# A transformer tail rewritten as one pipeline of 128-token blocks, and two existing norm pipelines re-ordered, on one Trainium2 core

## The chip, the core and the metric

The kernel is one program on one NeuronCore of a Trainium2 chip. The metric is the device time of one execution in microseconds. The engines are named as in the profile: PE multiplies matrices (PEld loads its stationary operand), DVE, ACT and POOL are the vector, scalar and general engines, SP issues the transfers to and from HBM. Each runs its own instruction stream; they meet only at semaphores.

## What is computed

Two layers on 1024 tokens of width 512. Each of the four blocks (attention, quantised SwiGLU, attention, mixture of experts) is wrapped the same way. Between two blocks two norms therefore meet: the one that closes a block and the one that opens the next.

```
x = x + layernorm(attention0(layernorm(x)))
x = x + layernorm(swiglu(layernorm(x)))          # 4-bit weights
x = x + layernorm(attention1(layernorm(x)))
x = x + layernorm(mixture(layernorm(x)))
# mixture: logits = x @ W_router.T (8 experts), softmax, the two best, renormalised -> w
#          h = x @ lora_A.T (8 experts x rank 16)
#          out = x @ W_base.T + b_base + 2 * (h * w) @ lora_B.T
```

All large products are made from float32 split into a high and a low part of a rounded format (`..h`, `..l`), three matmuls for one: high by high, high by low, low by high (`three`, `products`).

## The kernel before

The 1024 tokens are eight blocks of 128 (`TB = 8`), a block being a tile of 128 partitions x 512. Everything is static code; the order in which a function writes an engine's instructions is that engine's order.

**`class Seam`** joins two blocks of the network, as a pipeline over the token blocks. It stands in the stage `s1` (`finish_layer0`: output projection of attention 0, then norm, residual, norm, transpose) and at the end of the stage `f0` (`swiglu`), which this text calls the second seam. Per token block it does: statistics of the block's output (DVE), square root (ACT `root`), reciprocal and normalisation into `x_new` (DVE), addition of the residual `x_in` (POOL), statistics of `x_new` (DVE), root (ACT), reciprocal and shift (DVE), the second normalisation `xn` (ACT), four transposes (PE), the rounded high part `xh` (ACT) and the low part `xl` (DVE). Step s of `vector` serves block s in its first half, block s-1 in its second norm, and block s-2 in the low part; the low part of block s-2 stands last in the step.

**`seam`** is the older form, over halves of four token blocks with all engines taking turns. It stands twice in the tail: as `s3` after attention 1 (norm, residual, norm, transposes), and as `s4`, the last norm and residual. Between them lies **`lora_mixture`** (stage `m`): PE transposes the weights of the mixture, which lie in HBM as the reference has them, ACT and DVE split them; PE makes the router logits and h for all tokens, then the eight blocks of the base product (12 matmuls and a plain float32 bias matmul each) in `core.banks`, ACT copies them to `acc`; DVE chooses the experts for all tokens in 14 steps meanwhile; at the end come the products of the experts and DVE's additions. A stage ends with a barrier of all engines.

What touches the change: in `Seam` the waits `x_ready`, `rooted`, `hi`, `xn_ready`; in the tail the whole of `s3`, `m` and `s4`. Line 379 is `products`, line 372 the transposes of `Seam.tensor`, line 1759 the transposes of the one-hot tables that `s1` makes beside its projections, line 364 the low part, line 1963 the additions of the last hidden tile in the second seam.

## Time and profile before

| | |
|---|---|
| time, median of 3 runs (lowest, highest) | 1895.56 us (1895.49, 1896.5) |
| profiled execution: its time, its span | 1898.52 us, 1896.8 us |
| mean granted TensorE clock | 0.952 of 2.4 GHz |
| busy: PE, PEld, DVE, ACT, POOL | 1698.3, 1323.8, 1057.6, 797.5, 643.2 us |
| bytes read from HBM, written | 53.75 MB, 13.63 MB |

The span runs from the first to the last instruction; the time of an execution is a little longer. Busy shares are means over stages that are bound by different things, so the rows further down are taken stage by stage.

### The profile page before, as it was taken

What the parts mean: (1) busy time and instruction counts of PE and PEld (TensorE: products, weight loads), DVE (VectorE), ACT (ScalarE), POOL (GpSimd) and SP (SyncE); (2) the same over time, 40 slices, a digit from 0 to 9 for tenths busy, and PEclk for the clock granted to TensorE, in tenths of its full rate; (3) what the DMA queues carried; (4) which work ended last, traced back from release to release, by engine and by line L of the source; (5) the groups of instructions that cost most, each with busy time, mean ns of one, the idle gap of its engine ahead of it and who ended that gap; (6) DMA issues with size and microseconds to landing.
All of it is one profiled execution on the core that took longest, in us unless ns stands there. A gap on an engine that the chain in (4) does not pass through costs nothing. (4 is left out here: it accounts for less than half of the span.)

```text
span 1896.8 us, 28103 instructions
## 1 busy us (share of the span) xinstructions
PE 1698.3 (90%) x8922; PEld 1323.8 (70%) x8922; DVE 1057.6 (56%) x2304; ACT 797.5 (42%) x1764; POOL 643.2 (34%) x622
## 2 busy tenths in 40 slices
PE   4979999866999947899999999999999999999575
PEld 3845555454777735788888888888888888888453
DVE  3467777374555563555555555646455555556644
ACT  3137777732222232544433534444444445344241
POOL 3023222243333322443433633543434435324301
PEclk9979999977999977999999999999999999999888
DMA  3631211022112011000000000010000000000212
GB/s 112 139 57 42 36 20 19 2 91 67 34 44 75 4 61 45 7 24 29 22 6 28 22 6 28 22 33 6 22 28 22 6 28 22 17 0 12 79 45 89
DMA packets 69897, 68.63 MB, mean 36 GB/s; under 512 B 10549, under 2 KB 47047, under 8 KB 69818
## 3 DMA queue, kind: packets, MB, share of 16 engines
q1 hardware_dynamic: 69832, 67.82, 13.2%
q8 instruction: 34, 0.56, 0.1%
q14 instruction: 31, 0.25, 0.0%
HBM read 53.75 MB, written 13.63 MB: 36 GB/s over the span
## 5 line engine op out<-in xcount | busy, mean ns | idle before, releaser
L1177 POOL TENSOR_TENSOR a_probs<-a_probs,a_rinv 128x128 f32<-128x128 f32 (+7 forms) x256 | 285.6, 1147 | 596.6 <-DVE a_rinv L1369 596.6
L1386 DVE TENSOR_TENSOR a_pt_l<-bank,a_pt_h 128x256 fp32r<-128x256 f32 (+1 forms) x448 | 219.9, 499 | 384.6 <-ACT a_pt_h L1288 378.7
L1288 ACT ACTIVATE a_pt_h<-bank 128x256 fp32r<-128x256 f32 (+1 forms) x448 | 199.0, 445 | 535.0 <-PE bank L1526 533.8
L1330 DVE CUSTOM_DVE_ANT_0 a_probs<-slot,mask 128x1024 f32<-128x1024 f32 (+7 forms) x256 | 192.0, 753 | 57.6 <-PE slot L379 54.4
L1526 PE MATMUL bank<-ident,a_probs 128*128 128x128 f32 x1152 | 205.3, 278 | 15.5 <-DVE a_pt_l L1386 8.3
L828 DVE CUSTOM_DVE_ANT_0 a_junk<-slot,mask 128x128 f32<-128x128 f32 (+7 forms) x256 | 180.9, 752 | 59.2 <-PE slot L850 57.9
L1251 ACT ACTIVATE a_probs<-a_probs,a_low 128x1024 f32<-128x1024 f32 (+7 forms) x256 | 197.7, 777 | 19.3 <-DVE a_low L1330 16.0
L812 ACT ACTIVATE a_pt<-bank 128x512 f32<-128x512 f32 (+3 forms) x384 | 161.4, 499 | 56.8 <-PE bank L877 54.4
L1526 PEld LDWEIGHTS bank<-ident,a_probs 128*128 128x128 f32 x1152 | 142.9, 142 | 55.9 <-DVE a_pt_l L1386 23.5
L379 PE MATMUL bank<-a_pt_h,a_vh 128*128 128x256 f32 (+1 forms) x448 | 178.3, 398 | 0.0
L379 PE MATMUL slot<-a_kh,a_qh 128*128 128x512 f32 (+3 forms) x384 | 133.7, 348 | 12.7 <-DVE a_vt L1342 5.5
L379 PE MATMUL bank<-a_pt_h,a_vl 128*128 128x256 f32 (+1 forms) x448 | 143.6, 321 | 0.0
L379 PE MATMUL bank<-a_pt_l,a_vh 128*128 128x256 f32 (+1 forms) x448 | 143.5, 320 | 0.0
L379 PE MATMUL slot<-a_kh,a_ql 128*128 128x512 f32 (+3 forms) x384 | 133.5, 348 | 0.0
L379 PE MATMUL slot<-a_kl,a_qh 128*128 128x512 f32 (+3 forms) x384 | 132.9, 346 | 0.0
L379 PE MATMUL slot<-xh,a_wqh 128*128 128x512 f32 x256 | 102.7, 401 | 0.0
L379 PE MATMUL slot<-a_wo_h,a_at_h 128*128 128x512 f32 x256 | 100.9, 394 | 1.5 <-DVE a_at_l L1375 1.5
L379 PE MATMUL slot<-xl,a_wqh 128*128 128x512 f32 x256 | 100.7, 393 | 0.0
L379 PE MATMUL slot<-xh,a_wql 128*128 128x512 f32 x256 | 100.7, 393 | 0.0
L379 PE MATMUL slot<-a_wo_h,a_at_l 128*128 128x512 f32 x256 | 100.3, 392 | 0.0
L379 PE MATMUL slot<-a_wo_l,a_at_h 128*128 128x512 f32 x256 | 100.0, 391 | 0.0
L379 PEld LDWEIGHTS slot<-a_kh,a_qh 128*128 128x128 f32 x384 | 72.4, 189 | 27.9 <-DVE a_vt L1342 6.9
(286 smaller groups left out, 3610.2 us busy)
## 6 DMA issues: line engine op xcount, KB each, us to landing
wq_raw<-in_L_attn_w_q SPq DMA_DIRECT2D x32, 256.0 KB, 6.1
a_wo_raw<-in_L_attn_w_o SPq DMA_DIRECT2D x32, 256.0 KB
f_raw<-in_L_ffn_qweight_gu SPq DMA_DIRECT2D x80, 64.0 KB, 2.2
s_x_in<-x_after SPq DMA_DIRECT2D x4, 1024.0 KB, 5.6
a_q_stack<-q_parts SPq DMA_DIRECT2D x30, 128.0 KB
f_raw<-in_L_ffn_qweight_down SPq DMA_DIRECT2D x10, 256.0 KB, 3.3
q_first<-q_parts SPq DMA_DIRECT2D x18, 128.0 KB, 4.3
acc<-in_L_attn_resid SPq DMA_DIRECT2D x2, 1024.0 KB, 5.6
```

The source lines that it names most:

```text
L379: mm = pe.matmul(out, w, m, start=start and n == 0, stop=stop and n == len(pairs) - 1)
L812: act.activation(pt[n % PT][:, j, 0:w], ring_bank(it)[:, 0:w], ACT.Exp, scale=-1.0).then_inc(ring_free, 1)
L828: dve.tensor_tensor_reduce(junk[:, s_home[n][0] * HALF:s_home[n][0] * HALF + w], score_bank(n, 0, w), mask[:, T - w:T], 1.0, 3e38, ALU.add ...
L1177: pool.tensor_tensor(block_of(u, b), block_of(u, b), rinv[:, u % NB, b:b + 1].to_broadcast([P, width(u, b)]), ALU.mult).then_inc(norm_done, 1)
L1251: act.activation(block_of(u, b), block_of(u, b), ACT.Exp, bias=low[:, i, b:b + 1], scale=-1.0, accum_out=sums[:, i, b:b + 1]).then_inc(exp ...
L1288: act.activation(pt_h[:, n % 4, c:HALF], tbank[n % 2][:, c:HALF], ACT.Copy).then_inc(pt_hi, 1)
L1330: dve.tensor_tensor_reduce(block_of(u, b), slot_of(n)[:, 0:w], mask[:, T - w:T], 1.0, 3e38, ALU.add, ALU.min, low[:, i, b:b + 1]).then_inc ...
L1386: dve.tensor_tensor(pt_l[:, n % 4, c:HALF], tbank[n % 2][:, c:HALF], pt_h[:, n % 4, c:HALF].bitcast(F32), ALU.subtract).then_inc(pt_lo, 1)
L1526: t = pe.transpose(tbank[n % 2][:, b * P:(b + 1) * P], block_of(u, b)[:, kb * P:(kb + 1) * P], ident[:, :])
```

## The change

1. **Seam, both places.** The statistics of the second norm are no longer taken a step later but at the end of the same step. DVE makes y = out * rstd + x in one instruction (`y`), the constant shift of the first norm is added on POOL (`x`, only for the residual that is stored), and the second norm works on y directly, since a constant per token doesn't change it. The low part moves to block s-3 and to the middle of the step; ACT's second root moves to the step's end. There are `TB + 3` steps. The residual comes in and goes out through one buffer `x`.
2. **Tail.** `s3`, `m` and `s4` become `finish_layer1`, one stage. Its front is a `Seam` on `acc` that keeps the new x in SBUF (`keep`); the router and h are one product of 136 columns per token block (`hidden`), the base product and the experts' product of a block accumulate in one PSUM bank (`base`, `experts`), the choice of experts runs in two rounds of four blocks, and the last norm reads PSUM. The bias is two rounded one-row matmuls.
3. **Weights.** The host hands the mixture's weights over transposed and joined (`m_weights` 512 x 648, `m_up` 128 x 512); the transposes of weights go.

The diff, cut to its core (leading blanks of each piece taken off):

```diff
 def load(self, sp, b):
-    if b >= self.RING:
-        sp.wait_ge(self.x_ready, b - self.RING + 1)
-    sp.dma_start(self.x_in[:, b % self.RING, :], self.src[b]).then_inc(self.x_loaded[b % self.RING], 16)
+    r = b % self.RING
+    if b >= self.RING and self.keep is None:
+        sp.wait_ge(self.stored[r], 16 * (b // self.RING))
+    elif b >= self.RING:
+        sp.wait_ge(self.y_ready, b - self.RING + 1)
+    sp.dma_start(self.x[:, r, :], self.src[b]).then_inc(self.x_loaded[r], 16)
...
 for b in range(TB):
-    if b + self.RING < TB:
-        self.load(sp, b + self.RING)
     sp.wait_ge(self.x_ready, b + 1)
-    sp.dma_start(self.dst[b], self.x_new[:, b % self.RING, :]).then_inc(self.stored[b % self.RING], 16)
+    sp.dma_start(self.dst[b], self.x[:, b % self.RING, :]).then_inc(self.stored[b % self.RING], 16)
+    if b and b - 1 + self.RING < TB:
...
 def gpsimd(self, pool, b):
     r = b % self.RING
-    pool.wait_ge(self.x_loaded[r], 16 * (b // self.RING + 1))
-    pool.wait_ge(self.normed, b + 1)
-    pool.tensor_tensor(self.x_new[:, r, :], self.x_new[:, r, :], self.x_in[:, r, :], ALU.add).then_inc(self.x_ready, 1)
+    pool.wait_ge(self.y_ready, b + 1)
+    pool.wait_ge(self.shifted[0], b + 1)
+    to = self.x[:, r, :] if self.keep is None else self.keep[:, b, :]
+    pool.tensor_tensor(to, self.y[:, r, :], self.shift[0][:, b:b + 1].to_broadcast([P, D]),
...
-if not last and 0 <= s - 1 < TB:
-    self.root(act, 1, s - 1)
 if last:
     return
...
     act.wait_ge(self.turned, b + 1)
     act.activation(self.turned_to[0][:, :, b * P:(b + 1) * P], self.turn_banks[b % 2][:, :].rearrange("p (k t) -> p k t", k=KT),
                    ACT.Copy).then_inc(self.hi, 1)
+if s < TB:
+    self.root(act, 1, s)
...
 def inverse(self, dve, i, b):
     dve.wait_ge(self.rooted[i], b + 1)
     dve.reciprocal(self.rstd[i][:, b:b + 1], self.std[i][:, b:b + 1]).then_inc(self.inverted[i], 1)
+def shift_of(self, dve, i, b):
     dve.wait_ge(self.inverted[i], b + 1)
     dve.scalar_tensor_tensor(self.shift[i][:, b:b + 1], self.mv[i][:, b, 0:1], -1.0, self.rstd[i][:, b:b + 1],
                              ALU.mult, ALU.mult).then_inc(self.shifted[i], 1)
 def vector(self, dve, s):
     last = self.turned_to is None
     if s < TB:
         self.ready(dve, s)
         self.statistics(dve, 0, s, self.out(s))
     if not last and 0 <= s - 1 < TB:
-        dve.wait_ge(self.x_ready, s)
-        self.statistics(dve, 1, s - 1, self.x_new[:, (s - 1) % self.RING, :])
-    if s < TB:
-        dve.wait_ge(self.rooted[0], s + 1)
-        dve.reciprocal(self.rstd[0][:, s:s + 1], self.std[0][:, s:s + 1]).then_inc(self.inverted[0], 1)
-        dve.wait_ge(self.inverted[0], s + 1)
-        if s >= self.RING:
-            dve.wait_ge(self.stored[s % self.RING], 16 * (s // self.RING))
-            if not last:
-                dve.wait_ge(self.xn_ready, s - self.RING + 1)
-        dve.tensor_scalar(self.x_new[:, s % self.RING, :], self.out(s), self.mv[0][:, s, 0:1], self.rstd[0][:, s:s + 1],
-                          ALU.subtract, ALU.mult).then_inc(self.normed, 1)
-    if last:
-        return
-    if 0 <= s - 1 < TB:
         self.inverse(dve, 1, s - 1)
-    b = s - 2
-    if 0 <= b < TB:
+        self.shift_of(dve, 1, s - 1)
+    b = s - 3
+    if not last and 0 <= b < TB:
         dve.wait_ge(self.hi, b + 1)
         cols = slice(b * P, (b + 1) * P)
         dve.tensor_tensor(self.turned_to[1][:, :, cols], self.turn_banks[b % 2][:, :].rearrange("p (k t) -> p k t", k=KT),
                           self.turned_to[0][:, :, cols].bitcast(F32), ALU.subtract).then_inc(self.lo, 1)
+    if s < TB:
+        r = s % self.RING
+        self.inverse(dve, 0, s)
+        dve.wait_ge(self.x_loaded[r], 16 * (s // self.RING + 1))
+        if s >= self.RING:
+            dve.wait_ge(self.x_ready, s - self.RING + 1)
+            if not last:
+                dve.wait_ge(self.xn_ready, s - self.RING + 1)
+        dve.wait_ge(self.inverted[0], s + 1)
+        dve.scalar_tensor_tensor(self.y[:, r, :], self.out(s), self.rstd[0][:, s:s + 1], self.x[:, r, :],
+                                 ALU.mult, ALU.add).then_inc(self.y_ready, 1)
+        self.shift_of(dve, 0, s)
+        if not last:
+            dve.wait_ge(self.y_ready, s + 1)
+            self.statistics(dve, 1, s, self.y[:, r, :])
...
 def project(b):
     pe.wait_ge(at_lo, 4 * (b // 4 + 1))
     if b >= 2:
-        pe.wait_ge(way.normed, b - 1)
+        pe.wait_ge(way.y_ready, b - 1)
...
+def finish_layer1(core, consts, acc, xh, xl, x_src, out, io):
...
+@block.sync
+def _(sp):
+    for b in range(2):
+        way.load(sp, b)
+    sp.dma_start(w_raw[:, :, :], io["m_weights"].rearrange("(k p) n -> p k n", p=P)).then_inc(w_loaded, 16)
+    sp.dma_start(b_raw[:, :], io["m_up"]).then_inc(b_loaded, 16)
+    sp.dma_start(bias[:, :], io["L1_ffn_b_base"].rearrange("(a n) -> a n", a=1)).then_inc(bias_loaded, 16)
+    sp.dma_start(before[:, :, :], io["before"]).then_inc(bias_loaded, 16)
+    for b in range(2, TB):
+        way.load(sp, b)
+    for b in range(TB):
+        sp.wait_ge(o_ready, b + 1)
+        sp.dma_start(dst[b], o[:, b % 4, :]).then_inc(stored[b % 4], 16)
+    for i in range(4):
+        sp.wait_ge(stored[i], 32)
...
+@block.gpsimd
+def _(pool):
+    def low(n):
+        hi, lo, raw = splits[n]
+        pool.wait_ge(w_hi, n + 1)
+        pool.tensor_tensor(lo, raw, hi.bitcast(F32), ALU.subtract).then_inc(w_lo, 1)
...
+def weigh(r):
+    pool.wait_ge(gates_set, r + 1)
+    if r:
+        pool.wait_ge(hg_turned, r)
+    pool.tensor_tensor(hg[:, :, :, :], hs[:, blocks(r), 0:ER].rearrange("p b (e r) -> p b e r", r=RANK),
+                       gated[:, blocks(r), :].unsqueeze(3).to_broadcast([P, ROUND, EXPERTS, RANK]),
+                       ALU.mult).then_inc(hg_set, 1)
+def add(b):
+    pool.wait_ge(normed, b + 1)
+    pool.tensor_tensor(o[:, b % 4, :], o[:, b % 4, :], x2[:, b, :], ALU.add).then_inc(o_ready, 1)
+way.gpsimd(pool, 0)
+for n in range(len(splits)):
+    low(n)
+for b in range(1, TB):
+    way.gpsimd(pool, b)
+pool.wait_ge(way.x_ready, TB)
+weigh(0)
+for b in range(ROUND):
+    add(b)
+weigh(1)
+for b in range(ROUND, TB):
+    add(b)
...
 @block.scalar
 def _(act):
...
+def copy_h(b):
+    act.wait_ge(h_done, b + 1)
+    act.activation(hs[:, b, :], bank_of["h", b][:, 0:NH], ACT.Copy).then_inc(h_copied, 1)
...
+def norm(b):
+    act.wait_ge(shifted, b + 1)
+    if b >= 4:
+        act.wait_ge(stored[b % 4], 16)
+    act.activation(o[:, b % 4, :], out_bank(b), ACT.Identity, scale=rstd[:, b:b + 1],
+                   bias=shift[:, b:b + 1]).then_inc(normed, 1)
+way.scalar(act, 0)
+act.wait_ge(w_loaded, 16)
+for n in range(KT):
+    act.activation(splits[n][0], splits[n][2], ACT.Copy).then_inc(w_hi, 1)
+act.wait_ge(b_loaded, 16)
+act.activation(splits[KT][0], splits[KT][2], ACT.Copy).then_inc(w_hi, 1)
+act.wait_ge(bias_loaded, 32)
+act.activation(splits[KT + 1][0], splits[KT + 1][2], ACT.Copy).then_inc(w_hi, 1)
+act.activation(one_h[:, :], ones[0:1, :], ACT.Copy).then_inc(w_hi, 1)
+for s in range(1, TB):
+    way.scalar(act, s)
+    if s >= 4:
+        copy_h(s - 4)
+exponentials(0)
+way.scalar(act, TB)
+copy_h(4)
+way.scalar(act, TB + 1)
+high(0)
+copy_h(5)
+root(0)
+copy_h(6)
+copy_h(7)
+exponentials(1)
+for b in range(ROUND):
+    norm(b)
+    if b + 1 < ROUND:
+        root(b + 1)
+high(1)
+root(ROUND)
+for b in range(ROUND, TB):
+    if b + 1 < TB:
+        root(b + 1)
+    norm(b)
...
 @block.vector
 def _(dve):
...
+def below(r):
+    rows = hs[:, blocks(r), ER:NH]
+    dve.wait_ge(h_copied, (r + 1) * ROUND)
+    step(dve.tensor_reduce(top[:, blocks(r)], rows, AX.X, ALU.max))
+    dve.tensor_tensor(prob[:, blocks(r), :], rows, top[:, blocks(r)].unsqueeze(2).to_broadcast([P, ROUND, EXPERTS]),
+                      ALU.subtract).then_inc(below_top, 1)
...
+for s in range(TB):
+    way.vector(dve, s)
+dve.wait_ge(bias_loaded, 32)
+below(0)
+way.vector(dve, TB)
+choose(0)
+way.vector(dve, TB + 1)
+way.vector(dve, TB + 2)
+low(0)
+statistics(0)
+below(1)
+for b in range(1, ROUND):
+    statistics(b)
+    inverse(b - 1)
+    if b == 1:
+        choose(1)
+inverse(ROUND - 1)
+low(1)
+for b in range(ROUND, TB):
+    statistics(b)
+    if b > ROUND:
+        inverse(b - 1)
+inverse(TB - 1)
...
+def hidden(b):
+    pe.wait_ge(way.lo, b + 1)
+    n = RING.index(("h", b))
+    if n >= 2:
+        wait_taken(RING[n - 2])
+    products(pe, bank_of["h", b][:, 0:NH], [pr for k in range(KT) for pr in three(
+        *x_of(k, b), wh[:, k, D:NW], wl[:, k, D:NW])]).then_inc(h_done, 1)
...
+def base(b):
     if b >= 4:
...
-products(pe, lora_bank(b), three(hth[:, toks], htl[:, toks], bth[:, :], btl[:, :])).then_inc(outs, 1)
+    pe.wait_ge(normed, b - 3)
+products(pe, out_bank(b), [pr for k in range(KT) for pr in three(*x_of(k, b), wh[:, k, 0:D], wl[:, k, 0:D])],
+         True, False)
+pe.matmul(out_bank(b), one_h[:, :], bias_h[:, :], start=False, stop=False)
+pe.matmul(out_bank(b), one_h[:, :], bias_l[:, :], start=False, stop=False)
...
+def turn_hidden(r):
+    pe.wait_ge(hg_set, r + 1)
+    wait_taken(RING[RING.index(("g", r)) - 2])
+    for a in range(ROUND):
+        t = pe.transpose(bank_of["g", r][:, a * P:(a + 1) * P], hg[:, a, :, :].rearrange("p e r -> p (e r)"), ident[:, :])
+    t.then_inc(hg_turned, 1)
+def experts(b):
+    pe.wait_ge(hg_lo, b // ROUND + 1)
+    products(pe, out_bank(b), three(hth[:, b % ROUND, :], htl[:, b % ROUND, :], bh[:, :], bl[:, :]),
+             False, True).then_inc(out_done, 1)
+for b in range(3):
+    way.tensor(pe, b)
+pe.wait_ge(w_lo, len(splits))
+pe.wait_ge(w_hi, len(splits) + 1)
+for b in range(ROUND):
+    way.tensor(pe, b + 3)
+    hidden(b)
+    base(b)
+way.tensor(pe, 7)
+hidden(4)
+hidden(5)
+turn_hidden(0)
+experts(0)
+experts(1)
+hidden(6)
+experts(2)
+experts(3)
+hidden(7)
+base(4)
+base(5)
+turn_hidden(1)
+base(6)
+base(7)
+for b in range(ROUND, TB):
+    experts(b)
...
-seam(core, "s3", consts, acc, xh, xl, x_scr[1], x_scr[2], True, False, loads)
-lora_mixture(core, consts, acc, xh, xl, inputs)
-seam(core, "s4", consts, acc, xh, xl, x_scr[2], out.rearrange("b t d -> (b t) d"), True, True)
+finish_layer1(core, consts, acc, xh, xl, x_scr[1], out.rearrange("b t d -> (b t) d"), io)
...
+import numpy as np
+down = arrays["L1_ffn_lora_A"].reshape(EXPERTS * RANK, D)
+up = arrays["L1_ffn_lora_B"].transpose(0, 2, 1).reshape(EXPERTS * RANK, D)
+return {"m_weights": np.concatenate([arrays["L1_ffn_W_base"].T, down.T, arrays["L1_ffn_W_router"].T], axis=1),
+        "m_up": np.ascontiguousarray(up)}
```

What stands now on DVE in one step of the seam in `s1` (names: `bank` the projection, `s_small` the small per-token values, `xl` the low part). Before:

```order
L327 BN_STATS s_small<-bank 128x6
L329 BN_AGGR s_small<-s_small 128x2
L327 BN_STATS s_small<-s_x_new 128x6
L329 BN_AGGR s_small<-s_small 128x2
L348 RECIPROCAL s_small<-s_small 128x1
L354 TENSOR_SCALAR s_x_new<-bank,s_small 128x512
L333 RECIPROCAL s_small<-s_small 128x1
L335 SCALAR_TENSOR_TENSOR s_small<-s_small 128x1
L364 TENSOR_TENSOR xl<-bank,xh 128x4x128
```

and in the changed kernel:

```order
L336 BN_STATS s_small<-bank 128x6
L338 BN_AGGR s_small<-s_small 128x2
L342 RECIPROCAL s_small<-s_small 128x1
L346 SCALAR_TENSOR_TENSOR s_small<-s_small 128x1
L362 TENSOR_TENSOR xl<-bank,xh 128x4x128
L342 RECIPROCAL s_small<-s_small 128x1
L373 SCALAR_TENSOR_TENSOR s_y<-bank,s_small,s_x 128x512
L346 SCALAR_TENSOR_TENSOR s_small<-s_small 128x1
L336 BN_STATS s_small<-s_y 128x6
L338 BN_AGGR s_small<-s_small 128x2
```

The low part went from the end of the step to its middle, and the second statistics from the middle to the end; one tiny instruction is new.

ACT at the start of the changed tail (`m_small` the roots of the seam, `m_wh` the high parts of the weights, `m_xn` the normalised block):

```order
L311 ACTIVATE m_small<-m_small,eps 128x1 x2
L2193 ACTIVATE m_wh<-m_w_raw 128x648 x4
L2195 ACTIVATE m_bh<-m_b_raw 128x512
L2197 ACTIVATE m_bias_h<-m_bias 1x512
L2198 ACTIVATE m_one_h<-ones 1x128
L311 ACTIVATE m_small<-m_small,eps 128x1
L325 ACTIVATE m_xn<-m_y,m_small 128x512
```

The splitting of the weights stands ahead of the seam's second step; before, the splits stood behind the whole seam, after PE's transposes.

## Rows read from the trace of the kernel before

**Rows 1.** Busy time by stage of the tail: front seam, mixture, last norm.
```profile
core 0: us, PE busy (x) PEld busy (x) DVE busy (x) ACT busy (x) POOL busy (x), PEclk, DMA share, GB/s
1787.00:1818.50 31.50, 7.81 (x32) 6.29 (x32) 24.63 (x55) 12.46 (x21) 10.54 (x8) 0.57 0.60 185
1818.50:1877.00 58.50, 55.47 (x228) 36.45 (x228) 17.60 (x31) 12.99 (x20) 1.04 (x1) 0.97 0.00 1
1877.00:1896.80 19.80, 0.00 (x0) 0.00 (x0) 13.53 (x30) 1.88 (x3) 5.10 (x4) 0.60 0.58 212
```

**Rows 2.** Timeline of DVE in s1: start, duration, instruction, [idle before].
```profile
410.16 0.70 DVE L327 BATCH_NORM_STATS2 s_small<-bank 128x6 f32<-128x512 f32 x1 [2.05 <-PE bank L379]
...
429.02 0.69 DVE L364 TENSOR_TENSOR xl<-bank,xh 128x512 fp32r<-128x512 f32 x1 [1.36 <-ACT xh L323]
...
433.85 0.69 DVE L364 TENSOR_TENSOR xl<-bank,xh 128x512 fp32r<-128x512 f32 x1 [1.36 <-ACT xh L323]
...
441.68 0.16 DVE L335 SCALAR_TENSOR_TENSOR s_small<-s_small 128x1 f32<-128x1 f32 x1
...
444.52 0.69 DVE L364 TENSOR_TENSOR xl<-bank,xh 128x512 fp32r<-128x512 f32 x1 [0.63 <-ACT xh L323]
```

**Rows 3.** Timeline of PE in s1, transposes around one projection.
```profile
413.63 0.60 PE L1759 MATMUL slot<-ident,s_hots 128*128 128x128 f32 x4
414.07 0.60 PE L372 MATMUL bank<-ident,s_xn 128*128 128x128 f32 x4
...
417.31 0.60 PE L1759 MATMUL slot<-ident,s_hots 128*128 128x128 f32 x4
```

**Rows 4.** Groups by form: busy us, mean ns of one, idle before.
```profile
L354 DVE TENSOR_SCALAR f_x_new<-acc,f_small 128x512 f32<-128x512 f32 x8 | 4.4, 546 | 0.3
L519 DVE SCALAR_TENSOR_TENSOR p_rl<-p_rot,p_rh 128x512 fp32r<-128x512 f32 x10 | 6.9, 692 | 15.8 <-ACT p_rh L482 15.8
L1144 POOL TENSOR_TENSOR a_wql<-wq_raw,a_wqh 128x512 fp32r<-128x512 f32 x32 | 41.3, 1290 | 2.6
L474 ACT ACTIVATE p_wh<-w 128x2560 fp32r<-128x2560 f32 x2 | 4.5, 2321 | 0.0
L2127 ACT ACT_TABLE_LOAD x1 | 1.3, 1283 | 0.0
```

**Rows 5.** Timeline of DVE in the second seam.
```profile
678.85 0.68 DVE L327 BATCH_NORM_STATS2 f_small<-acc 128x6 f32<-128x512 f32 x1
...
704.21 0.68 DVE L1963 TENSOR_TENSOR acc<-acc,bank 128x512 f32<-128x512 f32 x1
...
709.49 0.68 DVE L1963 TENSOR_TENSOR acc<-acc,bank 128x512 f32<-128x512 f32 x1
...
716.23 0.16 DVE L335 SCALAR_TENSOR_TENSOR f_small<-f_small 128x1 f32<-128x1 f32 x1
...
719.08 0.69 DVE L364 TENSOR_TENSOR xl<-bank,xh 128x512 fp32r<-128x512 f32 x1 [0.63 <-ACT xh L323]
```

**Rows 6.** A stretch with transfers (columns of Rows 1), and landing of 256 KB.
```profile
1791.00:1793.00 2.00, 0.00 (x0) 0.00 (x0) 1.60 (x5) 0.30 (x1) 0.00 (x0) 0.50 1.04 400
...
s_x_in<-in_L_attn_resid SPq DMA_DIRECT2D x8, 256.0 KB, 2.9
```

**Rows 7.** Timeline of PE: first matmul of two neighbouring base products.
```profile
1841.06 0.50 PE L379 MATMUL bank<-m_wth,xh 128*128 128x512 f32 x1
...
1845.07 0.50 PE L379 MATMUL bank<-m_wth,xh 128*128 128x512 f32 x1
```

**Rows 8.** Timeline of DVE: third and last step of choosing the experts.
```profile
1838.02 0.22 DVE L2162 TENSOR_REDUCE m_tot<-m_prob 128x8 f32<-128x64 f32 x1 [0.40 <-ACT m_prob L2127]
...
1843.15 0.22 DVE L2175 SCALAR_TENSOR_TENSOR m_gated<-m_gated,m_tot 128x64 f32<-128x64 f32 x1
```

**Rows 9.** Timelines of DVE and POOL in the front seam of the tail.
```profile
1796.78 5.41 DVE L203 TENSOR_SCALAR acc<-acc,s_mv,s_rstd 128x512 f32<-128x512 f32 x4
...
1793.99 10.54 POOL L153 TENSOR_TENSOR acc<-acc,s_x_in 128x512 f32<-128x512 f32 x8 [23.58 <-DMA s_x_in<-x_after]
```

**Rows 10.** Timeline of the SP queue: the two stores of the output.
```profile
1888.15 3.98 SPq L143 DMA_DIRECT2D out_x<-acc  x2
```

283 lines of the change are left out of this document (113 added, 170 removed).

## The prediction

> **What bounds the kernel now.** I read the busy time by stage of the tail first [rows 1]. The tail is 109.8 us of the span in three pieces. The front seam takes 31.5 us in which PE is busy 7.8 and its clock is granted at 0.57; the mixture takes 58.5 us with PE busy 55.5, so that piece is PE's; the last norm takes 19.8 us with PE at nothing. PE's 63.3 us of work therefore stand in 109.8: that is what a pipeline can win from. Then the timeline of DVE in the two seams [rows 2, 5]. In s1 one low part follows the next after 4.83 us (429.02 to 433.85), and DVE stood idle for 1.36 us of it, ahead of the low part, waiting for ACT's high part. The second seam has the same form with an addition in each of its later steps, 5.28 us from one to the next. So the seams are bound by DVE's own order, about 3.47 us of work (4.83 less 1.36) and a wait within the step.
>
> **Seam in s1.** The low part now belongs to a block three steps back, whose high part is long there, so the 1.36 us go. What is late next: the second root was put at the end of ACT's step and is asked for 0.8 us into the next one (after the first statistics), so it isn't. The y instruction has two tensors; the only such one in the trace takes 0.69 us [rows 4], and the statistics behind it must wait for its end: about as long as the normalisation from PSUM that goes. Two tiny instructions less or more are 0.1 us. A step is 3.47 to 3.6 us on DVE; I take 3.55. PE needs 3.68 us where the one-hot tables are turned beside it (413.63 to 417.31, [rows 3]), 0.44 less without, so steps 3 to 6 go at about 3.65 and the last at 3.55. The first steps don't change: step 2 begins when a product at half clock is done, 410.16 in either kernel [rows 2]. Then step 3 at 413.7, steps 4, 5 and 6 at 417.35, 421.0 and 424.6, step 7 at 428.2; with unpacking behind it (0.9) step 8 begins at 432.65. From its shift to the end of the last low part it is a chain through ACT, PE and ACT that the trace has as 3.53 us (441.68 to 445.21, [rows 2]). New end 436.3 against 445.2: **8.9 us**. The bounds: 7 with a step of 3.8, 9.5 with 3.47.
>
> **Second seam.** Here the instruction that goes takes 0.55 us and y 0.69 [rows 4], with the wait for its end 0.26 more. 3.47 from s1 less the dearer PSUM form plus y gives 3.46 without an addition, 4.17 with one (5.28 less 1.36 plus 0.26, [rows 5]). From 678.85: step 0 takes 3.0 (the roots still wait), steps 1 and 2 3.0 (no low part yet), step 3 3.5, steps 4 to 7 4.17 each: 708.1. Then 0.6 to the shift and the chain of 3.54 (716.23 to 719.77, [rows 5]): 712.25 against 719.77, **7.5 us**, bounds 6 and 8.5.
>
> **Tail, its head.** It starts at 1788.25 in both. The weights (1.33 MB) come behind two blocks (0.52 MB). At 400 GB/s, and with 2.9 us for 256 KB less 0.65 for its bytes, so 2.25 of fixed time [rows 6], that is 1795.1; with an allowance for issues, 1795.9. ACT splits them in its queue ahead of the seam's step 1: 0.9 ns a column from the 2560-column form [rows 4], 0.65 a piece, four of them, then the up weights, the bias and the ones, 4.0 in all: 1799.9. Behind that wait stand step 1's roots, so DVE stands still too. This is the new wait of the change, about 7 us long. From there step 1 takes 2.1, step 2 3.0, step 3 3.5, and xn of block 3 is there 2 us into step 4: 1810.5. POOL makes its six low parts meanwhile (1.63 us for 648 columns at the 1290 ns of 512, [rows 4]), until 1805.8, so they aren't the last. PE starts block 0 at **1810.5**.
>
> **Tail, first half.** A 128-column matmul with its load is 0.11 us (0.44 for four), and 12 products of 512 are 2.80 (3.68 less 0.88), 0.233 each [rows 3]. A block is four transposes 0.45, `hidden` 12 of 136 columns 1.4, `base` 14 x 0.233 = 3.26: 5.1 us. Before, `base` alone was 4.01 [rows 7], the plain float32 bias included. Four blocks are 20.4, and the first runs at half clock until the clock rises, which I set at 2.9 more (nothing to 5.1): 1833.8. DVE's seam at 3.5 a step would be faster than that, but ACT's copy of each h stands in its order, so the seam walks with PE. Then the transposes of block 7 and `hidden` 4 and 5: 1837.05. The experts of round 0 need h of block 3 (1830.6), its copy, two steps of DVE, a table load of 1.28 [rows 4] and the exponential: 1832.5. Choosing took 5.35 us for 8 blocks (1838.02 to 1843.37, [rows 8]); five of its 12 steps halve, so between 2.7 and 5.35, I take 3.9. POOL's weighing 1.2 (one input is a broadcast, so below the 1.29 of [rows 4]); turning 0.45, the high and the low part 1.5: 1839.55. PE idles 2.1 us.
>
> **Tail, second half.** Four blocks of experts and `hidden` 6 and 7: 5.6, 1845.15. `base(4)` takes the bank of block 0, so it waits for the last norm of block 0, and ACT has copies of h 6 and 7 and round 1's exponential with two table loads ahead of that: 1848.05. `base(5)` waits for norm 1, which DVE gives after round 1's choosing: 1853.1, done 1856.4. Turning of round 1 waits for POOL, which has four additions ahead of the weighing: 1858.6. Then turning, `base` 6 and 7 and four experts, 0.45 + 6.5 + 2.8: **1868.35**. Behind the last product: statistics of the last blocks at DVE's 1.1 a block, root, norm, POOL's addition, 6.0 to 1874.3; a store of 256 KB 2.9 [rows 6] where 1 MB went out last, issued at 1891.8, 5 us before the end [rows 10]. End 1877.3, **19.4 us** less.
>
> **Sum.** 8.9 + 7.5 + 19.4 = 35.8. The profiled execution took 1898.52 us, 1.7 over its span of 1896.8, and stands 3.0 above the median. 1898.5 - 35.8 = 1862.7 for it, 1859.8 against the median of 1895.56: **1860**.
>
> **A rule against the change.** In the front seam four normalisations of DVE took 5.41 us beside POOL's run of additions of 1.3 each, where the same instruction alone is 0.55 [rows 9, 4]: one of these two engines waits for the other there. Whether y, which in the tail and the second seam reads two tensors from SBUF, is caught in the same way no row shows. In the tail, y of blocks 1 and 2 and round 1's choosing meet POOL's low parts and additions. If they wait: two of at most 1.63 at the head and one of 1.3, 4.6 us, hence 1864.4.
> The Trainium skill, GPSIMD Engine Reference, section Key points, says that POOL shares its SBUF interfaces with the vector engine and contends with instructions that read two SBUF tensors as well as with those in a two-port mode. By that rule it is the 4.6 us, without it nothing.
>
> **The rivals.**
> - DVE and POOL collide, as above: 1864.4. The trace has one such case, of another form of instruction; chance 0.12.
> - The waits of the two rounds are worse than laid out: the clock falls at each of the four waits of PE behind 1837, and each time some 2 us of products run at half speed (as the granted 0.57 of [rows 1] shows for sparse work), and the copies of h hold the seam back. 10 us more, 1870; 0.18.
> - The waits close: rounds overlap with base products as drawn but the roots and table loads hide. PE then idles not 9.0 us behind 1837 but none: 1851; 0.08.
> - The seams' reorder gives nothing, because the second root at the end of ACT's step becomes what step s waits for: only the tail's 19.4, 1876. Against it: nothing asks for that root before DVE's first statistics of the next step are through. 0.03.
> - Slower: the clock stays at 1.2 GHz in the pipelines. In s1 12 products would take 5.1 us instead of 2.8 and a step 6.3 instead of 4.83, over five steps 8 lost in place of 8.9 won; the tail's 47.4 us of PE work (eight blocks of 5.8 with their experts, and two turnings) double, some 9 of it in the idle time, 35 more, 16 lost in place of 19.4 won; with 7.5 won in the second seam, 1912. It decides from about three quarters of that. Against it: through the mixture the granted clock is 0.97 [rows 1]. 0.02.
>
> **How the numbers follow.** The forecast has 0.57, and its own range is 1855 to 1866: the bounds of the seams (-3, +1.6), the weights' landing (1 either way), choosing (2.4 either way). The range takes in the collision, the worse rounds and the hidden ones: 1850 to 1872. Below 0.2%, 3.8 us, this measurement tells nothing from no change. Faster 0.96, same 0.01, slower 0.03.
>
> **What would show it.** Each step, in the changed profile: DVE's low parts in s1 3.6 us apart with nothing idle ahead of them, 4.2 in the second seam; ACT idle some 2.5 us and more until the weights land, and the second `m_xn` near 1803 less the 16.4 us won earlier; PE from there in blocks of 5.1; three waits of PE ahead of `base(4)`, `base(5)` and the second turning, of 2.9, 1.9 and 2.2. I am wrong if the seams' steps keep an idle piece ahead of the roots, if the head's wait for the weights is much longer than 7 us, or if the clock falls in the second half.

## The result: 22.1 us less, and the tail gave a third of what was forecast for it

| | before | changed |
|---|---|---|
| median of 4 runs on one chip (lowest, highest) | 1895.53 us (1890.58, 1896.5) | 1873.40 us (1872.96, 1874.2) |
| profiled execution: time, span | 1898.52, 1896.8 us | 1874.2, 1872.5 us |

The ratio is 0.9889, with a 95% interval of 0.9872 to 0.9906: faster, by 17.8 to 24.3 us. The forecast was 1860 with a range of 1850 to 1872, so the result lies 1.4 us outside. In the traces the span fell by 24.3 us; the profiled execution of before stood 3.0 above its median and the one of the changed kernel 0.8 above, which is the difference to 22.1.

The three pieces, read in the changed kernel's profile as in [rows 2, 5, 1]. First DVE in `s1`, the end of three low parts:

```profile
418.50 0.69 DVE L362 TENSOR_TENSOR xl<-bank,xh 128x512 fp32r<-128x512 f32 x1
422.17 0.68 DVE L362 TENSOR_TENSOR xl<-bank,xh 128x512 fp32r<-128x512 f32 x1
...
435.94 0.69 DVE L362 TENSOR_TENSOR xl<-bank,xh 128x512 fp32r<-128x512 f32 x1 [0.63 <-ACT xh L330]
```

The low parts are 3.67 us apart instead of 4.83 [rows 2], with no idle time ahead of them, and the seam ends at 436.6 where it ended at 445.2: 8.6 us won. DVE in the second seam:

```profile
669.43 0.68 DVE L336 BATCH_NORM_STATS2 f_small<-acc 128x6 f32<-128x512 f32 x1
...
691.26 0.65 DVE L1976 TENSOR_TENSOR acc<-acc,bank 128x512 f32<-128x512 f32 x1
...
695.53 0.65 DVE L1976 TENSOR_TENSOR acc<-acc,bank 128x512 f32<-128x512 f32 x1
...
703.28 0.69 DVE L362 TENSOR_TENSOR xl<-bank,xh 128x512 fp32r<-128x512 f32 x1 [0.63 <-ACT xh L330]
```

4.27 us from one addition to the next, where [rows 5] have 5.28; the end is at 704.0 instead of 719.8. Up to here 15.8 us are won of a forecast of 16.4. The stretch between there and the tail, whose code is the same, was 1.4 us shorter in this execution, so that the tail starts at 1771.04 instead of 1788.25, 17.2 us earlier. Nothing shows that the 1.4 us are the change's: among kernels of this text with the same code ahead of the tail, the tail starts anywhere from 1766.5 (`warm`) to 1772.9 us (`warm_all`). From there to the end it takes 101.5 us instead of 108.5: 7.1 won, where 19.4 were forecast. Some names for the tail: the "turning" of a round is `turn_hidden`, PE's transposes of the weighted h of four blocks; the "experts" are PE's products behind it; a "shift" is `shift_of` or its like in the last norm, minus mean times reciprocal root, one number a partition. The busy time of the tail by stage (until the first block of PE, until the first experts, until PE's last product, the rest), in the columns of [rows 1]:

```profile
1771.00:1797.30 26.30, 3.35 (x12) 2.15 (x12) 16.66 (x42) 11.90 (x24) 13.09 (x10) 0.51 0.44 142
1797.30:1828.30 31.00, 29.30 (x152) 23.58 (x152) 18.15 (x54) 11.51 (x27) 5.22 (x5) 0.86 0.01 2
1828.30:1861.50 33.20, 26.70 (x108) 19.68 (x108) 13.19 (x38) 9.23 (x17) 6.25 (x5) 0.90 0.08 32
1861.50:1872.50 11.00, 0.11 (x1) 0.00 (x0) 4.47 (x11) 3.66 (x7) 5.01 (x4) 0.61 0.26 95
```

PE has nearly nothing to do in the first and the last of them, 37.3 us together, and in the two in the middle it is busy 56.0 of 64.2 at a granted clock of 0.86 and 0.90. So two things are to be looked for: what makes the head and the end long, and where PE runs at half its clock.

The head, timelines of ACT, DVE and POOL, in order of time:

```profile
1779.42 2.64 ACT L2193 ACTIVATE m_wh<-m_w_raw 128x648 fp32r<-128x648 f32 x4 [3.71 <-DMA m_w_raw<-in_m_weights]
1783.27 1.55 POOL L2136 TENSOR_TENSOR m_wl<-m_w_raw,m_wh 128x648 fp32r<-128x648 f32 x1
1783.79 1.58 DVE L373 SCALAR_TENSOR_TENSOR m_y<-acc,m_small,m_x 128x512 f32<-128x512 f32 x1
1784.78 2.00 POOL L2136 TENSOR_TENSOR m_wl<-m_w_raw,m_wh 128x648 fp32r<-128x648 f32 x1
1785.29 1.50 DVE L346 SCALAR_TENSOR_TENSOR m_small<-m_small 128x1 f32<-128x1 f32 x1
```

This is the most instructive place of the profile. y takes 0.75 us alone; here it begins 0.52 us into POOL's low part and takes 1.58. The next low part of POOL begins while y still runs and takes 2.00 instead of 1.55. Then the shift, one element a partition and 0.16 us long elsewhere, takes 1.50, and ends at 1786.79, when POOL's instruction ends (1786.78). In these rows the two engines take turns by whole instructions, in the order in which they come, with no semaphore between them. The end of the kernel, timelines of POOL and DVE:

```profile
1862.43 1.26 POOL L2148 TENSOR_TENSOR m_o<-m_o,m_x 128x512 f32<-128x512 f32 x1 [13.13 <-ACT m_o L2187]
1862.44 1.26 DVE L2277 SCALAR_TENSOR_TENSOR m_shift<-m_mv,m_rstd 128x1 f32<-128x1 f32 x1
1864.59 1.26 POOL L2148 TENSOR_TENSOR m_o<-m_o,m_x 128x512 f32<-128x512 f32 x1 [0.91 <-ACT m_o L2187]
1864.61 1.26 DVE L2277 SCALAR_TENSOR_TENSOR m_shift<-m_mv,m_rstd 128x1 f32<-128x1 f32 x1
```

Twice the shift comes 0.01 or 0.02 us behind POOL's addition and lasts as long as that. And five pieces of the chain of work that ended last (start, duration, what):

```profile
1800.91 5.13 PE slot L392 x12
...
1813.95 2.82 PE slot L392 x12
...
1837.03 1.39 DVE m_eq L2249
...
1850.01 4.34 PE slot L392 x12
...
1855.01 2.98 PE slot L392 x12
```

The twelve products of `base` take 2.8 to 3.0 us, and 5.13 in the first block and 4.34 in `base` 6, the first one behind the second turning. The granted clock (the third number from the right) of the first block and of `base` 6:

```profile
1797.40:1806.60 9.20, 9.20 (x30) 7.34 (x30) 6.30 (x19) 2.43 (x7) 2.08 (x2) 0.54 0.01 3
1849.80:1854.20 4.40, 4.40 (x14) 3.25 (x12) 0.69 (x1) 0.60 (x1) 0.00 (x0) 0.61 0.01 3
```

So PE runs there at 1.2 GHz for most of the time, and at 2.4 between 1806.6 and 1822.7, where the granted clock is 1.00.

### The profile page after: what moved, and what is told of

It is laid out like the page before. It is cut to its first block and busy times, and to the rows that moved or that the text cites. A ratio compares the mean times of both kernels' runs of the same rounds, so it can differ in the third digit from the quotient of the medians.

```text
span 1872.5 us, 28202 instructions
## 1 busy us (share of the span) xinstructions
PE 1691.6 (90%) x8934; PEld 1325.6 (71%) x8934; DVE 1057.2 (56%) x2347; ACT 806.4 (43%) x1792; POOL 653.3 (35%) x633
## 3 DMA queue, kind: packets, MB, share of 16 engines
HBM read 51.65 MB, written 11.53 MB: 34 GB/s over the span
## 5 line engine op out<-in xcount | busy, mean ns | idle before, releaser
L392 PE MATMUL slot<-a_wo_h,a_at_l 128*128 128x512 f32 x256 | 100.3, 392 | 0.0
L793 POOL TENSOR_SCALAR_AFFINE_SELECT a_pt<-a_pt 128x512 f32<-128x512 f32 x64 | 40.8, 638 | 149.7 <-ACT a_pt L825 149.7
```

Source lines behind the costliest of these rows:

```text
L392: mm = pe.matmul(out, w, m, start=start and n == 0, stop=stop and n == len(pairs) - 1)
L793: pool.affine_select(tile, tile, [[0, GH], [1, P]], ALU.is_ge, 0.0, base=0, channel_multiplier=-1).then_inc(sel_done, 1)
```

## The experiments

Eighteen kernels. Each was timed in the same session as the kernel before; the ratio is to that. "Tail" is the time from DVE's first statistics of the tail to the end of the span, in the profiled execution; "weights" is when ACT begins to split them, counted from the same start (fetched ahead, it doesn't wait). That landing varies by 1.5 us from one execution to the next, so differences of tails under 1 us aren't read. A profiled execution can stand far from its kernel's median (`tail_only` 6.6 us below it, `warm` 3.8 below, `warm_all` 2.8 above).

| kernel | median us | ratio to before (95%) | tail us | weights |
|---|---|---|---|---|
| changed | 1873.40 | 0.9889 (0.9872 to 0.9906) | 101.4 | 8.3 |
| seams_only | 1880.97 | 0.9913 (0.9899 to 0.9926) | 108.8 | |
| tail_only | 1889.42 | 0.9953 (0.9939 to 0.9966) | 100.3 | 8.2 |
| dve_lows | 1872.61 | 0.9869 (0.9854 to 0.9884) | 99.2 | 9.2 |
| dve_adds | 1865.38 | 0.9827 (0.9813 to 0.984) | 94.4 | 9.3 |
| round_order | 1863.82 | 0.9838 (0.9824 to 0.9852) | 95.7 | 9.5 |
| warm | 1871.29 | 0.9882 (0.9864 to 0.99) | 99.2 | 9.1 |
| splits_later | 1874.33 | 0.9896 (0.9879 to 0.9912) | 101.8 | 9.4 |
| warm_all | 1870.53 | 0.9861 (0.9843 to 0.9878) | 98.7 | 9.5 |
| best_a | 1858.86 | 0.9802 (0.9786 to 0.9818) | 86.7 | 8.5 |
| best_a_warm | 1855.49 | 0.9782 (0.9766 to 0.9798) | 83.8 | 9.3 |
| best_b | 1854.00 | 0.9775 (0.976 to 0.979) | 79.5 | ahead |
| weigh_first | 1868.89 | 0.9858 (0.9836 to 0.988) | 99.2 | 9.7 |
| end_adds | 1871.31 | 0.9871 (0.9852 to 0.989) | 98.8 | 8.1 |
| prefetch | 1872.63 | 0.988 (0.9861 to 0.9899) | 98.0 | ahead |
| best_c | 1853.53 | 0.9778 (0.9761 to 0.9795) | 79.5 | ahead |
| best_d | 1849.65 | 0.9756 (0.9742 to 0.9771) | 79.5 | ahead |
| spare_only | 1875.90 | 0.9899 (0.9881 to 0.9916) | 102.1 | 9.3 |
| pool_copies | 1872.05 (one run) | | 102.1 | 9.3 |

Faster than the changed kernel with intervals that don't touch are only `dve_adds`, `round_order` and the five `best_` versions. What the other edits gain is read in the trace of one execution each.

**Theory.** The tail's missing 12.3 us are made by POOL's instructions standing in DVE's way (head, second round, end) and by PE's half clock behind its waits. **Rivals:** the seams and the tail disturb each other; the wait for the weights; the order of the second round alone.

### The two halves of the change apart

`seams_only` is the changed kernel up to attention 1 with the tail of before, `tail_only` the other way round.

> The re-ordered seams in both places with the tail of before. If the two parts of the change don't touch each other, it gains what the trace shows up to the start of the tail, 17.2 us, and the time is 1878.3. If the stage of attention 1 was only quicker by chance, 15.8: 1879.7. Rival: a part of the missing gain was lost in the seams' neighbours, then the tail of this kernel is not 108.5 us long as before but longer, and the gain is nearer to 12.

> The seams of before with the new tail. The new tail was 101.5 us where the old one was 108.5, so 7 us: 1888.5. Rival: the new tail would have given the 19.4 that were forecast, and loses 12 to something that the shorter seams ahead of it bring: 1876.

Measured 16.7 and 8.3 us less than before, 25.0 together, where the whole gives 22.1 with intervals of some 3 us. The tails are as long as before (108.8 for 108.5) and as in the changed kernel (100.3 for 101.4). So no sign is left that the parts disturb each other: the miss is in the new tail itself.

### Low parts of the weights on DVE

```diff
-                for n in range(len(splits)):          # POOL
-                    low(n)
+                    dve.tensor_tensor(lo, raw, hi.bitcast(F32), ALU.subtract).then_inc(w_lo, 1)
+                way.vector(dve, 1, all_lows)          # DVE, in the idle time of step 1
```

> The changed kernel, with the six low parts of the weights on DVE instead of POOL, in DVE's idle time of step 1. Theory of the collision: y of blocks 1 and 2 take 0.75 instead of 1.58 and 1.34, the two tiny shift instructions 0.16 instead of 1.50 and 0.75, in all 3.5 us less, against DVE being busy with the low parts 1.4 us longer than it waits now: the first block of PE starts 1.8 us earlier (26.3 less 1.8 = 24.5 us behind the start of the tail). Rival, the long instructions have another cause (the transfers that run then, or the PE): they stay long, and the first block starts 1.4 us later, at 27.7.

Timeline of DVE in this kernel:

```profile
1779.69 3.06 DVE L2223 TENSOR_TENSOR m_wl<-m_w_raw,m_wh 128x648 fp32r<-128x648 f32 x4 [4.53 <-ACT m_wh L2187]
...
1784.14 0.75 DVE L374 SCALAR_TENSOR_TENSOR m_y<-acc,m_small,m_x 128x512 f32<-128x512 f32 x1
1784.81 0.15 DVE L346 SCALAR_TENSOR_TENSOR m_small<-m_small 128x1 f32<-128x1 f32 x1
```

y and the shift are back at 0.75 and 0.15, so the collision theory holds and its rival (transfers) falls. The first block starts 24.9 us behind the start of the tail instead of 26.3, though the weights came 0.9 us later. DVE also makes a low part in 0.77 us that takes POOL 1.55. At the first experts 2.3 us are won, 0.9 of them because the clock rose earlier in the first block of this execution (its `base` took 4.21 us for 5.13). There PE's products fell to half clock (2.5 us for 1.5), and at the second turning 0.7 are left. The tail is 2.2 us shorter all the same, since `base` 6 ran at full clock this time; the section on idle products comes back to it. The timed runs put the kernel 0.2% below the changed one, which the intervals don't tell apart.

### Additions on DVE, the weighing's place, and the end alone

Three kernels. `dve_adds` moves all eight additions of the last norm from POOL to DVE, `weigh_first` only moves POOL's weighing of round 1 ahead of additions 1 to 3, `end_adds` moves only the last four additions.

```diff
-                for b in range(ROUND):                # POOL, weigh_first
-                    add(b)
-                weigh(1)
-                for b in range(ROUND, TB):
-                    add(b)
+                add(0)
+                weigh(1)
+                for b in range(1, TB):
+                    add(b)
```

> The changed kernel, with the eight additions of the last norm on DVE instead of POOL. Theory of the collision: in round 1 one step of choosing and two shift instructions go back from 1.39, 0.99 and 0.97 to 0.44 and 0.16, the last blocks' two shifts of 1.26 likewise; the weighing of round 1 no longer stands behind four additions, so the second turning comes 3 to 4 us earlier; the last addition takes 0.75 instead of 1.27. In all some 7 us: 1866. Rival, without a collision: only the weighing's place and the last addition, 4 us: 1869.5, and the shifts stay near 1 us.

> The changed kernel with POOL's queue re-ordered: the weighing of round 1 behind the first addition instead of the fourth. Theory (the second turning is late by POOL's queue): the weighing follows the choosing at once, the second turning comes right behind base 5 and 3.1 us earlier, and with the wait gone base 6 keeps the full clock, 1.6 more: 1868.7. Rival (it is the collisions that make it late): the additions now fall on DVE's shifts of blocks 1 to 3, norm and base 6 wait, and 1.5 us remain: 1872.

> The changed kernel with only the last four additions on DVE. Theory of the collision: the two shifts of 1.26 us in the final chain go back to 0.16 and the last addition takes 0.7 for 1.27, while one addition of DVE enters the chain: PE's last product to the end goes from 10.9 us to 8.5, 1871. Rival: DVE's four additions fill the chain, 0.5 us or nothing: 1873.

Measured: `dve_adds` 7 us of the tail, as expected. `weigh_first` has the second turning without a wait (timeline of PE, no idle time in brackets), where the changed kernel waited 3.04 us:

```profile
1846.91 0.66 PE L2334 MATMUL bank<-ident,m_hg 128*128 128x128 f32 x4
```

Its `base` 6 is at full clock (two bases 7.25 us, 8.81 in the changed kernel), and PE's last product ends 2.2 us earlier. That the clock stayed because the wait was gone isn't shown by this one kernel: `dve_lows` below kept it behind the same wait. `end_adds` has, in the timeline of DVE,

```profile
1861.25 0.16 DVE L2279 SCALAR_TENSOR_TENSOR m_shift<-m_mv,m_rstd 128x1 f32<-128x1 f32 x1
1861.33 0.69 DVE L2233 TENSOR_TENSOR m_o<-m_o,m_x 128x512 f32<-128x512 f32 x1
```

and from PE's last product to the end 8.4 us instead of 10.9: the final chain's collisions, and the slower addition, cost 2.5. So the 7 of `dve_adds` are about 2.5 at the end, 2.2 by the place in the queue with its share of the clock, and the rest, by subtraction, the collisions in round 1 (one step of choosing at 1.39 for 0.44, two shifts at 0.97 for 0.16, all back at their short times in `dve_adds` but for one shift of 0.25).

### Idle products in PE's waits

`warm` puts 7, 9 and 12 unneeded products into a free bank ahead of the first block, `base` 4 and the second turning; `warm_all` also 5 ahead of the first experts and 3 ahead of `base` 5.

```diff
+                idle(7, 0)
                 for b in range(ROUND):
```

> The changed kernel, with PE given idle products into a free bank during three of its waits: 7 ahead of the first block, 9 ahead of base 4, 12 ahead of the second turning. Theory of the clock: base 6 goes from 4.3 us to 2.8, base 4 from 4.5 to 3 (which isn't on the path), and the clock rises some 3 us earlier in the first block, 1.5 us: in all 3 us less, 1870.4. Rival, the half clock isn't on the path, or the idle products cost as much as they bring: 1873.4.

> The changed kernel with idle products in all of PE's waits of the tail: 7 ahead of the first block, 5 ahead of the first experts, 9, 3 and 12 ahead of base 4, base 5 and the second turning. With 7, 9 and 12 the first block went from 9.3 us to 5.4, but the experts and hidden products behind the first turning fell to half clock instead and took 7.3 us for 5.7. Theory: that was the clock, fallen in the one wait left open; with it closed the tail is 5 us shorter than in the changed kernel (first block 3.4, base 6 1.8): 1868.4. Rival: the clock falls somewhere whatever fills the waits, then it is the 2.3 us of before: 1871.

In `warm` the first block ran at full clock, 5.4 us for 9.3, and of the 3.4 us won only 0.6 were left at the second turning. PE's products behind the first turning, in `warm` and then in the changed kernel:

```profile
1820.39 0.79 PE L392 MATMUL slot<-m_bh,m_hth 128*128 128x512 f32 x1 [1.41 <-DVE m_htl L2264]
1820.98 0.63 PE L392 MATMUL slot<-m_bl,m_hth 128*128 128x512 f32 x1
1821.41 0.63 PE L392 MATMUL slot<-m_bh,m_htl 128*128 128x512 f32 x1
```
```profile
1828.34 0.50 PE L392 MATMUL slot<-m_bh,m_hth 128*128 128x512 f32 x1 [1.41 <-DVE m_htl L2264]
1828.68 0.39 PE L392 MATMUL slot<-m_bl,m_hth 128*128 128x512 f32 x1
1828.91 0.40 PE L392 MATMUL slot<-m_bh,m_htl 128*128 128x512 f32 x1
```

Behind the same wait of 1.41 us they start 0.59 and 0.43 us apart in the one and 0.34 and 0.23 in the other. The slow stretch that was filled at the head came up at the next wait. Which wait costs the clock is not fixed by the code, either. `end_adds` has the head and the first round of the changed kernel, and there the first block's `base` took 3.94 us from its first start to its last end, where the changed kernel's took 5.34, and the first six products of the experts 2.93 for 1.67. In `base` 6 the six kernels with a wait of 3.04 to 3.06 us ahead of the second turning and a slow `base` 6 (the changed one, `end_adds`, `prefetch`, `splits_later`, `pool_copies`, `spare_only`) stand against two with the same wait and full clock. One of them is `dve_lows` (timeline of PE, then the chain):

```profile
1847.32 0.66 PE L2340 MATMUL bank<-ident,m_hg 128*128 128x128 f32 x4 [3.06 <-POOL m_hg L2138]
```
```profile
1847.97 2.78 PE slot L393 x12
```

In `warm_all` the products from the first block on are at full clock except in `base` 5, which still waited 1.32 us and was slow behind it, off the path (timeline of PE):

```profile
1842.06 0.80 PE L392 MATMUL slot<-m_wh,xh 128*128 128x512 f32 x1 [1.32 <-ACT m_o L2187]
1842.65 0.63 PE L392 MATMUL slot<-m_wl,xh 128*128 128x512 f32 x1
1843.08 0.63 PE L392 MATMUL slot<-m_wh,xl 128*128 128x512 f32 x1
```

Its tail is 98.7 us, 2.7 less than in the changed kernel with weights that landed 1.2 us later: 3 to 4 us of clock in one execution, where 5 were expected; the timed intervals of the two kernels overlap. The rest lies beside the choosing and the norms, for which `base` 4 and 5 still wait.

### Other orders

`splits_later` puts ACT's splitting one seam step later; `pool_copies` leaves the low parts of the weights out and lets POOL copy the raw weights in their place.

> The changed kernel with ACT's splitting of the weights put one step of the seam later, so that step 1 doesn't wait for the weights. Theory (the wait for the weights holds the whole seam, and costs one step for each step that stands behind it): the first block of PE starts 3.6 us earlier, 22.7 instead of 26.3 behind the start of the tail: 1869.8. Rival: the third and fourth blocks of the residual stand behind the weights in the queue and land too late, or POOL's low parts hit y of blocks 2 and 3 as they hit 1 and 2: between nothing and 2 us.

> The changed kernel with POOL copying the raw weights where it made their low parts, so its six instructions read one tensor and not two (the low parts are then wrong). If the collision needs an instruction of POOL that reads two tensors, y of blocks 1 and 2 take 0.75 us and the shifts 0.16. If any long instruction of POOL is enough, they stay at 1.3 us or more.

`splits_later`, timeline of DVE:

```profile
1782.12 1.58 DVE L373 SCALAR_TENSOR_TENSOR m_y<-acc,m_small,m_x 128x512 f32<-128x512 f32 x1
1783.63 1.50 DVE L346 SCALAR_TENSOR_TENSOR m_small<-m_small 128x1 f32<-128x1 f32 x1
...
1786.83 1.74 DVE L346 SCALAR_TENSOR_TENSOR m_small<-m_small 128x1 f32<-128x1 f32 x1
```

A step was saved and the collisions moved to y of block 2 and two shifts; the first block starts at 24.8, and the time is the same within the intervals: of the rival's two reasons it was the collisions. In `pool_copies` (one run, 1872.05) y took 0.83 and the shift 0.15. That doesn't answer its question, since a copy takes 0.73 us for 1.55 and all were over 0.28 us into y; `best_d` below answers it.

`round_order` finishes the norms of blocks 0 to 3 before round 1's router values are taken, and makes `base` 6 before the second turning.

```diff
                 root(0)
+                root(1)
                 copy_h(6)
+                norm(0)
+                norm(1)
+                root(2)
+                root(3)
                 copy_h(7)
+                norm(2)
+                norm(3)
                 exponentials(1)
```

> The changed kernel with another order behind the first round only: ACT and DVE finish the last norm of blocks 0 to 3 before they take the router's values of round 1, and PE makes base 6 before the second turning. Theory (the waits of the rounds come from the order and not from work): base 4, 5 and 6 start without a wait, the second turning stands ready when PE comes to it, PE ends at 1850 where it ended at 1861.5 in the profile of the changed kernel, 11 us less: 1862. Rival: round 1's choosing starts 2 us later than now behind the norms and POOL's additions hold it up by another 2 to 4, the second turning stays where it is, and it is 2 us at most: 1871.

31.6 us less than before, 9.5 less than the changed kernel: the expected 1862 within 2 us, although the products from its first experts on ran at half clock for 6.4 us and more:

```profile
1828.20:1834.60 6.40, 6.40 (x25) 5.63 (x23) 3.30 (x11) 2.50 (x6) 1.96 (x2) 0.50 0.00 0
```

`base` 4, 5, 6 and the second turning follow each other without a wait (10.8 us for three bases). None of the choosing's steps is held up, by luck as much as by the order: POOL's additions end at 1839.47, 0.07 us before the choosing's first step behind the exponential that reads two tensors. The waits of the second half came from the order and from the collisions that it brought with it; this kernel takes both away at once, and the end still has its two shifts of 1.26 us.

### What the best version is made of

`best_a` joins low parts on DVE, the other order, and the last four additions on DVE; `best_a_warm` adds idle products ahead of the first block and the first experts; `prefetch` alone, and `best_b` with `best_a`, fetch the raw weights during attention 1 (in `best_b` POOL makes their high parts, DVE the low parts behind step 2, and PE makes block 0 before it turns block 3); `best_c` adds idle products and puts `hidden` 6 into the wait behind the first turning.

```diff
                     load(0, "q", 2)
+                    for to, src_ in io["ahead"]:      # attention 1, queue SP
+                        sp.dma_start(to, src_).then_inc(ahead_loaded, 16)
```

> Three edits together: low parts of the weights on DVE, the other order behind round 0, and the last four additions on DVE. Each alone gave 2.2 us at the head, 10 us and about 2.5 us at the end. If they add up, 4.7 less than the order alone: 1859.1. Rival: the earlier first block is lost again, since the products behind the first turning fall to half clock: 1861.3.

> The same three edits, with idle products ahead of the first block (7) and ahead of the first experts (5). Theory: the first block at full clock gives 3.4 us and the experts with their hidden products another 3: 1852.7. Rival: DVE and ACT are then the bound of the first blocks and half of it is lost: 1856.

> The three edits, and the mixture's raw weights fetched during attention 1, POOL making their high parts as copies, DVE the low parts behind step 2, and PE making block 0 before it turns block 3. The wait for the weights is then gone: DVE has about 3.0 + 3.1 + 3.1 us of seam, 4.3 us of low parts and 1.9 us of step 3 ahead of the first hidden product, which comes 16 to 18 us behind the start of the tail where it was 25: 8 us less than the three edits alone, 1851. Rival: the fetch delays attention 1's own transfers, or the sparse start leaves PE at half clock longer: 1855 to 1859.

> The changed kernel with the raw weights fetched during attention 1 and everything else as it is (ACT splits, POOL makes low parts). Theory: ACT splits 3.7 us earlier, and the first block starts 3.7 us earlier, 22.6 behind the start of the tail; 1869.7. Rival: the head's gain is taken back at the experts of round 0, which fall to half clock as in the run with the three idle groups, 1.6 of it: 1871.3.

> The version with the weights fetched ahead, with two more edits: 12 idle products ahead of the first block, and hidden 6 put into PE's wait behind the first turning (ACT copies h 5 ahead of the high part). Theory: the first block at full clock, 2 us less (5.5 to 3.6 and the hidden product 2.6 to 1.4, less what the idle products overrun), and 1.3 us of waiting filled: 1851. Rival: the seam's DVE is then what PE waits for, and it is 1853.

`best_a` came out at its 1859, with the experts at full clock this time. `best_a_warm` won 3.4 of 6.4, all in the first block. In `prefetch` the first block starts at 22.5 (expected 22.6), and the experts fell to half clock (2.7 us for 1.5), as they also did in `end_adds`, without any fetch. Its tail is 3.4 us shorter than the changed kernel's, near the 3.7 of the theory; that the time gained little, as its rival had said, has another reason, which follows. In `best_b` the first hidden product comes 18.0 us behind the start, the tail is 79.5, and the time 3 us more than expected. `best_c` is no faster than `best_b`. The time is its rival's, the reason isn't: no wait for DVE stands behind block 0, but the idle products run 4.6 us, and the full clock in block 0 gives only 3.2 of them back.

The 3 us were in attention 1. In `prefetch`, `best_b` and `best_c` each turn of its loop took 130.4 to 130.5 us, and 129.8 to 130.0 in the kernel before and in every other kernel up to here.

> The best version with the fetched weights, with their buffers allocated at the other end of SBUF, so that attention 1's own tiles lie where they lay before. In that version and in the one that only fetches the weights ahead, each of the 7 turns of attention 1's loop took 130.45 us instead of 129.9, though the fetch itself runs in the first only. If the place of the tiles is the reason, the turns are 129.9 again and the time is 3.9 less: 1850.1. If it is the longer program of the queue or the fetch, they stay: 1854.

> The changed kernel with nothing but a buffer of 14.7 KB a partition that nobody uses, allocated ahead of attention 1's tiles. If the place of the tiles is the reason for the longer turns, they take 130.45 here too, 3.9 us in all: 1877.3. If not: 1873.4.

`best_d` is `best_b` with the fetched weights at the other end of SBUF, `spare_only` the changed kernel with an unused buffer ahead of attention 1's tiles:

```diff
+        spare = sb("spare", [P, 3680])
         attention(core, "a1", 1, consts, acc, xh, xl,
```

The same instruction of POOL in two turns that follow each other, in the changed kernel and in `spare_only`:

```profile
939.28 1.04 POOL L1155 CAST a_wkvh<-wkv_raw 128x1024 fp32r<-128x1024 f32 x1
...
1069.19 1.05 POOL L1155 CAST a_wkvh<-wkv_raw 128x1024 fp32r<-128x1024 f32 x1
```
```profile
937.06 1.04 POOL L1155 CAST a_wkvh<-wkv_raw 128x1024 fp32r<-128x1024 f32 x1
...
1067.48 1.04 POOL L1155 CAST a_wkvh<-wkv_raw 128x1024 fp32r<-128x1024 f32 x1
```

129.91 and 130.42 us. The place of the tiles is the reason, not the fetch: all full turns of `spare_only` take 130.4 to 130.5 us without a fetch, and those of `best_d`, with the fetch and the old place, 129.8 to 129.9. The times agree but wouldn't show it alone: `spare_only` is 18.9 us faster than the kernel before, where the changed kernel was 22.1, with intervals that overlap, and `best_d` takes 1849.65 us, 4.35 less than `best_b` (expected 3.9), of which 1.6 are the kernel before being quicker in that session. `best_d` is the fastest version: 0.9756 of the kernel before.

Where the 0.5 us a turn go, the traces say. Of PE's products of one turn (groups by form, changed kernel, then `spare_only`) those that make q, k and v from `xh` and `xl` are longer, all others as before:

```profile
L392 PE MATMUL slot<-xl,a_wqh 128*128 128x512 f32 x32 | 12.5, 390 | 0.0
```
```profile
L392 PE MATMUL slot<-xl,a_wqh 128*128 128x512 f32 x32 | 12.6, 395 | 0.0
```

There are 144 of them, 2 to 5 ns longer each, 0.5 us in all; PE's busy time of the turn goes from 126.87 to 127.36 us, at a granted clock of 1.00 in both. Why products from another place take longer stays open.

`best_d` also shows both directions of the collision in three rows, timelines of DVE and POOL:

```profile
1771.91 0.75 DVE L374 SCALAR_TENSOR_TENSOR m_y<-acc,m_small,m_x 128x512 f32<-128x512 f32 x1 [0.82 <-DMA m_x<-x_after]
1772.00 1.14 POOL L2143 CAST m_bh<-m_b_raw 128x512 fp32r<-128x512 f32 x1
1772.58 0.57 DVE L346 SCALAR_TENSOR_TENSOR m_small<-m_small 128x1 f32<-128x1 f32 x1
```

POOL's copy, 0.6 us alone and reading one tensor, comes behind y and waits for it; the shift comes behind the copy and waits for that, to 1773.15, where the copy ends (1773.14). So an instruction of POOL that reads one tensor is enough, and what the second comer pays is the rest of the other engine's instruction.

## Why the prediction was wrong, by its steps

**Right:** the seams. `s1` gave 8.6 for 8.9, the second 7.2 more for 7.5, by the steps that were named (3.67 for 3.65; 4.27 for 4.17). The end of `s1` and of the second seam were forecast within 0.6 us. In the second seam y reads two tensors from SBUF as in the tail and took 0.75 us in all eight blocks: POOL's only instruction there starts behind DVE's shift. **Right in kind:** the tail's three waits of PE ahead of `base` 4, `base` 5 and the second turning are there (2.69, 0.72, 3.04 for 2.9, 1.9, 2.2), and DVE's wait for the weights at the head is 7.10 us for "about 7".

**Wrong:** the tail's sum, 7.1 where 19.4 were forecast. The step that failed is the price of the collision of DVE and POOL, which the sum put at nothing: the rows have 8.1 us of it on the path. The clock (2.6 us short), the blocks' bias products (1.7) and the weights' landing (0.7) are the rest, and other terms came out some 0.7 us better. All times from the start of the tail:

| | forecast | measured | added to the miss |
|---|---|---|---|
| first block of PE starts | 22.25 | 26.3 | +4.1 |
| four blocks done | 45.55 | 51.65 | +2.0 |
| first experts | 51.3 | 57.3 | -0.1 |
| `base` 4 starts | 59.8 | 65.65 | -0.15 |
| second turning | 70.35 | 78.3 | +2.1 |
| PE's last product done | 80.1 | 90.5 | +2.45 |
| end | 89.05 | 101.45 | +2.0 |

1. **"PE starts block 0 at 1810.5" (the head):** the step priced y's collision at nothing. On DVE's path y of two blocks took 0.83 and 0.59 more and the shifts 1.34 and 0.59, 3.35 us; the weights landed 0.7 later. `dve_lows`, with y at 0.75 and the shift at 0.15, shows the collision.
2. **"A block is four transposes ..., 5.1 us":** measured 5.36. The two one-row bias products take 0.66, not 2 x 0.233. Over six bases with their blocks that is 1.7. The first block's clock was put at 2.9 and cost 3.9.
3. **"`base(5)` waits for norm 1, which DVE gives after round 1's choosing", and the turning behind it:** the choosing and two shifts were held up by POOL's additions, 0.95 + 2 x 0.81; shown by `dve_adds`, and the part of the queue's place by `weigh_first`.
4. **"Then turning, `base` 6 and 7 and four experts":** `base` 6 was mostly at half clock, 1.6 us, behind a wait of 3.04. In `weigh_first`, `dve_adds` and `round_order`, without the wait, it isn't; but in `dve_lows` and `tail_only` it isn't either, with the wait. So a wait of this length can cost the clock and need not, and that the wait alone did it stays open.
5. **"Behind the last product":** two shifts of 1.26 us, 2.2; shown by `end_adds`.

The collision was written down as a rival of 4.6 us and 0.12. The mechanism was right and its size was short for a reason: it was counted for the large instructions only (y and one step of choosing), while a shift of one element a partition waits just as long. The 8.1 us are the terms of items 1, 3 and 5 (3.35, 2.57, 2.2). [rows 9] had the hint: four normalisations took 5.41 us beside POOL's row of additions, where one takes 0.55 [rows 4], and nothing in it ties that to large instructions.

The Trainium skill, SBUF — State Buffer, section Who interferes with whom, says that a DVE instruction with two inputs in SBUF contends with any POOL instruction that reads SBUF, and that whichever issues first keeps the pair of ports for its whole length. By that rule the two-input shifts wait too, and the trace agrees: 0.75 to 1.50 for 0.16, ending with POOL's instruction within 0.03 us. The prediction had weighed the rule of the Trainium skill's GPSIMD Engine Reference, section Key points, but priced only y and one step of choosing by it.

The clock was the second part of the miss, 1.0 us in the first block and 1.6 in `base` 6. It too stood in the text as a rival only (10 us, 0.18), with the size too large: filling the waits brought 3 to 4 us, since part of the slow products lie beside the choosing and the norms.

## What to carry to other kernels

Before work is moved to POOL, list every DVE instruction with two SBUF inputs that can come beside it, the tiny ones first: each may wait for the rest of the POOL instruction, and a chain of norms has such an instruction in every block. Where a pipeline has waits between rounds, first try the order (norms of the finished blocks ahead of the next round's choice gave 9.5 us, a collision avoided with it), and count the clock once for the whole pipeline, as a filled wait can move the slow stretch to the next. Read the unchanged stages too: a buffer placed ahead of their tiles cost 0.5 us in each of seven turns.

## What the runs showed of the hardware

- An exclusive turn between DVE and POOL, in both directions: POOL's copy 1.14 us for 0.6 behind y, its low part 2.00 for 1.55, DVE's shift up to 1.74 for 0.16.
- PE at half clock behind short waits, not the same ones each time: products of 512 columns start 0.43 us apart behind a wait of 1.41 us in one kernel and 0.23 in another, and `base` 6 takes 4.34 us behind a wait of 3.04 in one and 2.78 behind 3.06 in another.
- DVE makes a low part of 128 x 648 from SBUF in 0.77 us, POOL in 1.55; POOL copies it in 0.73.
- A loop turn of attention 1 takes 129.9 or 130.45 us by where its tiles lie, with the same instructions; 144 products of PE are 2 to 5 ns longer.
- Landing of the same 1.3 MB behind the same two transfers: 8.1 to 9.7 us after the stage's start.
